# Queries stored in 31 runs with the heads inside, and three small operands kept in PSUM

### Which function is being tuned?

```python
# attention, 8 heads of width 64
a = -sum_w |q[b, s, h, w] - k[b, t, h, w]| / 8            # every query against every key
a = softmax(a with one zero row added, over s)
o = sum over heads of (a @ vf) + (a^T @ vb)
# product keys, per token and head
sim[p] = q_pk[p] @ pk_keys[p]                             # two lists of 64 scores
scores, idx = top_k(sim, 16)                              # in each list
score = scores[0][:, None] + scores[1][None, :]           # 256 pairs
index = idx[0][:, None] + 64 * idx[1][None, :]
final_scores, pk_idx = top_k(score, 16)
ind = take_along_axis(index, pk_idx)                      # rows of the tables
k = einsum(softmax(final_scores), keys_table[ind + 4096 * head])
v = einsum(softmax(final_scores), values_table[ind + 4096 * head])
out = causal_attention(q, k, v) @ Wo
```

### What was edited?

The tile of queries `qp` is stored as 31 x heads x 8 in place of heads x 248. VectorE reads it straight through and writes its ring tile in 31 strided pieces; ScalarE reads it permuted and writes straight; TensorE and the pass that fills `qp` take it with strides. The heads' mask (8 columns), the candidates' codes and the row 0 to 52 of positions move to PSUM, so that the products and comparisons of two tensors that read them take one operand from SBUF and one from PSUM. As the codes lie in bank 6, which the bias row and the values of the block use as well, these come two steps earlier in the first block of an iteration, and the pieces of the choice are spread otherwise. The split of tiles between the engines stays.

```diff
+QA = 31
...
-BIAS_AT, VB_AT = 2, 4
+BIAS_AT, BIAS_AT_FIRST = 2, 0
...
-KEYS_AT = {2: 1, 3: 2, 4: 2, 5: 2, 6: 2, 7: 1, 8: 2, 9: 2, 10: 2, 11: 1}
+KEYS_AT = {2: 1, 3: 2, 4: 1, 5: 2, 6: 2, 7: 2, 8: 2, 9: 2, 10: 2, 11: 1}
 KEYS_EXP, KEYS_TURN = 10, 12
-KEYS_AT_FIRST = {2: 1, 3: 2, 4: 1, 5: 2, 6: 2, 7: 1, 8: 2}
-KEYS_EXP_FIRST, KEYS_TURN_FIRST = 7, 10
+KEYS_AT_FIRST = {4: 2, 5: 2, 6: 2, 7: 2, 8: 2, 9: 1}
+KEYS_EXP_FIRST, KEYS_TURN_FIRST = 8, 10
...
-        qp = sb("qp", [P, H, NW])
+        qp = sb("qp", [P, QA, H, NW // QA])
...
-        cc = e_keys[0:HT, 1024 + H * CAND:1024 + 2 * H * CAND].rearrange("p (h c) -> p h c", h=H)
+        cc = psum[0:HT, 6, 0:H * CAND].rearrange("p (h c) -> p h c", h=H)
+        at_cand = psum[0:HT, 6, H * CAND:H * CAND + CAND]
...
+        own_head = psum[:, 5, 256:256 + H]
...
-                            ins = nc.scalar.activation(d[:, j % RING, g, :], qp[:, :, :].rearrange("p h n -> p (h n)"),
+                            ins = nc.scalar.activation(d[:, j % RING, g, :].rearrange("p (h a b) -> p h a b", h=H, a=QA),
+                                                       qp[:, :, :, :].rearrange("p a h b -> p h a b"),
                                                        ACT.Relu, bias=nx1t[:, k * BT + g * STEPS + j:k * BT + g * STEPS + j + 1])
...
-                                       qp[:, h, :], start=False, stop=False, skip_group_check=True)
+                                       qp[:, :, h, :], start=False, stop=False, skip_group_check=True)
...
-                        if j == BIAS_AT:
+                        if j == bias:
...
-                        if j == VB_AT:
+                        if j == bias + 2:
...
+            ch.link(V.tensor_copy(own_head, con[:, C_M8:C_M8 + H]))
...
-                    own = con[:, C_M8:C_M8 + H].unsqueeze(1).unsqueeze(1)
+                    own = own_head.unsqueeze(1).unsqueeze(1)
...
-                    cn.link(V.tensor_scalar(qp[:, h, :], s_of(h), bq[:, h:h + 1], wk_s[:, 4, h:h + 1],
+                    cn.link(V.tensor_scalar(qp[:, :, h, :], s_of(h).rearrange("p (a b) -> p a b", a=QA), bq[:, h:h + 1], wk_s[:, 4, h:h + 1],
                                             ALU.add, ALU.mult))
...
                 pairs_of(cc, code)
+                cn.link(V.tensor_copy(at_cand, con[0:HT, C_IOTA:C_IOTA + CAND]))
...
-                iota = con[0:HT, C_IOTA:C_IOTA + CAND]
...
                     cn.step(V.tensor_tensor(eq3, kf.unsqueeze(2).to_broadcast([HT, 2 * TOP, CAND]),
-                                            iota.unsqueeze(1).to_broadcast([HT, 2 * TOP, CAND]), ALU.is_equal))
+                                            at_cand.unsqueeze(1).to_broadcast([HT, 2 * TOP, CAND]), ALU.is_equal))
                     cn.step(V.tensor_tensor(eq4, eq4, cc[:, 2 * hg:2 * hg + 2, :].unsqueeze(2)
                                             .to_broadcast([HT, 2, TOP, CAND]), ALU.mult))
...
-                        ins = V.tensor_scalar(d[:, j % RING, g, :], qp[:, :, :].rearrange("p h n -> p (h n)"),
-                                              x1t[:, at + g * STEPS + j:at + g * STEPS + j + 1], 0.0, ALU.subtract, ALU.max)
+                        ins = V.tensor_scalar(d[:, j % RING, g, :].rearrange("p (h a b) -> p a h b", h=H, a=QA),
+                                              qp[:, :, :, :], x1t[:, at + g * STEPS + j:at + g * STEPS + j + 1], 0.0, ALU.subtract, ALU.max)
...
-                    if now and j == BIAS_AT + 1:
+                    if now and j == bias + 1:
...
-                    if now and j == VB_AT + 2:
+                    if now and j == bias + 4:
```

More of the change, by code:

```diff
@@ L137, in end @@
         assert self.n == self.per, (self.sem, self.n)
-TOK_LINKS, PREP_LINKS, BLK_LINKS, POST_LINKS, TOPK_LINKS, TILE_LINKS, SAVE_LINKS = 15, 14, 15, 10, 148, 3, 2
-SETUP_LINKS = 20
+TOK_LINKS, PREP_LINKS, BLK_LINKS, POST_LINKS, TOPK_LINKS, TILE_LINKS, SAVE_LINKS = 15, 14, 15, 10, 149, 3, 2
+SETUP_LINKS = 21
 CREDITED = ("tok_done", "exps_done", "av_ready", "topk_done", "v_ready", "ot_added", "at_read", "sims_read",
@@ L600, in blk @@
                 n, q, tile = BLOCKS * p + k, 4 * (p - 1) + k, tile_at(p, k, near, far)
+                bias = BIAS_AT if k else BIAS_AT_FIRST
                 if now:
```

### What does the profiler show before the change?

How to read it: one execution, slowest core, us unless ns; L and a number is a source line. 1 busy time by engine, 2 the same in 40 slices (tenths; PEclk the granted TensorE clock), 3 DMA queues, 4 the chain that set the end, 5 groups by cost and what they waited for, 6 DMA issues and landing times.

```text
span 6047.4 us, 121479 instructions
## 1 busy us (share of the span) xinstructions
PE 3774.7 (62%) x49160; PEld 2494.0 (41%) x49160; DVE 2889.3 (48%) x9943; ACT 3330.3 (55%) x2902; POOL 4233.0 (70%) x3972
## 2 busy tenths in 40 slices
PE   5965767677656767677656777677666677333223
PEld 3543444444443444444443444444444444222213
DVE  4663555545554555545454555445545555234321
ACT  3645877477636777477746677467746777100000
POOL 0004577777777777777777777777777777777775
PEclk7987888788878888788878888788878888655555
DMA  0001111211121111211121111211121111111111
GB/s 26 2 10 29 35 49 49 58 50 49 49 58 48 49 49 49 59 50 49 49 57 49 49 49 49 60 49 49 49 58 48 49 49 49 53 51 50 50 50 37
DMA packets 144096, 282.11 MB, mean 47 GB/s; under 512 B 74512, under 2 KB 75664, under 8 KB 143504
## 3 DMA queue, kind: packets, MB, share of 16 engines
q0 software_dynamic: 126976, 260.30, 15.2%
q1 hardware_dynamic: 16528, 13.68, 0.7%
HBM read 272.71 MB, written 1.02 MB: 45 GB/s over the span
## 4 chain that ended last, share of the span: by engine, by line
POOL 65%; issue 19%; PE 7%; ACT 4%; DVE 3%; DMA 1%; SPq 0%; POOLq 0%; DVEq 0%; PEldq 0%; ACTq 0%
POOL g_rows L370 65%; PE psum L611 3%; ACT ring L418 3%; PE psum L511 0%; PE psum L691 0%; PE psum L489 0%; PE psum L687 0%; DVE ti L929 0%; SPq L330 0%; PE psum L531 0%; PE psum L696 0%; PE psum L525 0%; DMA g_rows<-in_tables,idx 0%; PE psum L618 0%; DVE at_eq L975 0%
## 5 line engine op out<-in xcount | busy, mean ns | idle before, releaser
L370 POOL DMA_INDIRECT g_rows<-in_tables,idx x3968 | 4232.8, 1067 | 1765.8 <-issue 1682.2
L418 ACT ACTIVATE ring<-qp,nx1t 128x1984 f32<-128x1984 f32 x1580 | 2930.0, 1940 | 266.4 <-DVE vf L900 171.3
L611 PE MATMUL psum<-ring,wpat 128*32 128x248 f32 x32768 | 2148.1, 422 | 589.0 <-ACT ring L418 337.4
L611 PEld LDWEIGHTS psum<-ring,wpat 128*32 128x32 f32 x32768 | 1164.1, 124 | 1461.5 <-issue 438.6
L489 PE MATMUL psum<-g_rows,wz 128*32 128x128 f32 x7936 | 396.0, 354 | 1213.1 <-DMA g_rows<-in_tables,idx 1183.9
L805 DVE COPY acc<-psum 128x128 f32<-128x128 f32 (+1 forms) x256 | 74.0, 289 | 1700.5 <-PE psum L489 1680.8
L489 PEld LDWEIGHTS psum<-g_rows,wz 128*32 128x32 f32 x7936 | 308.5, 141 | 1308.2 <-issue 990.4
L407 ACT ACTIVATE sm<-psum,small 124x124 f32<-124x124 f32 (+1 forms) x256 | 104.0, 411 | 1316.6 <-DVE small L1004 1279.1
L1035 DVE TENSOR_SCALAR ring<-qp,x1t 128x1984 f32<-128x1984 f32 x468 | 569.4, 1249 | 109.4 <-PE psum L611 100.2
L812 DVE COPY kvt<-psum 128x128 f32<-128x128 f32 (+1 forms) x256 | 72.6, 284 | 498.1 <-PE psum L498 462.3
L929 DVE FIND_INDEX8 ti<-tv,e_keys 124x8 uint32<-124x64 f32 (+1 forms) x1536 | 295.8, 215 | 0.2
(11 more groups left out here) (165 smaller groups left out, 3508.6 us busy)
## 6 DMA issues: line engine op xcount, KB each, us to landing
g_rows<-in_tables,idx POOLq DMA_INDIRECT x3968
ring<-in_x SPq DMA_DIRECT2D x32, 279.0 KB
ring<-in_xT SPq DMA_DIRECT2D x8, 128.0 KB
out_h<-outb SPq DMA_DIRECT2D x32, 31.0 KB
wqh<-in_wqvT SPq DMA_DIRECT2D x2, 128.0 KB, 2.8
wvf<-in_wqvT SPq DMA_DIRECT2D x2, 128.0 KB, 2.8
wvb<-in_wqvT SPq DMA_DIRECT2D x2, 128.0 KB, 2.7
wqo<-in_wqT SPq DMA_DIRECT2D x2, 128.0 KB, 2.9
```

The source lines that it names most:

```text
L370: nc.gpsimd.indirect_dma_start(g_rows[:, u % SLOTS, i, :], None, tables, bass.IndirectOffsetOnAxis(idx[:, t, at_tok:at_tok + 1], 0))\
L418: ins = nc.scalar.activation(d[:, j % RING, g, :], qp[:, :, :].rearrange("p h n -> p (h n)"), ACT.Relu, bias=nx1t[:, k * BT + g * STEPS + ...
L611: ins = mm(s_of(h, slice(32 * g, 32 * g + 32)), wpat[:, h, 15 - j:47 - j], d[:, j % RING, g, h * NW:h * NW + NW], start=(j == 0 and h % 2 ...
```

### How fast was the old version?

| | before |
|---|---|
| median of the timed runs, us | 6062.45 |
| the profiled execution's own time, us | 6049.37 |
| its span, us | 6047.4 |
| GpSimd (POOL) busy, us | 4233.0 (70%), 3968 indirect DMAs |
| TensorE (PE) busy, us | 3774.7 (62%) |
| ScalarE (ACT) busy, us | 3330.3 (55%) |
| VectorE (DVE) busy, us | 2889.3 (48%) |
| chain that ended last | POOL 65%, issue 19%, PE 7%, ACT 4%, DVE 3% |

### What was expected?

The prediction took GpSimd, issuing DMAs without a pause, to bound the kernel from some 640 us on. It summed 6062 - 390 (gain) + 98 (slower tiles) = 5770 us, between 5680 and 5890 us.

### Faster or slower?

The kernel now needs 5.0% less time.

The kernel after takes 5757.55 us, the median of four runs (5752.47 to 5763.78), against 6061.11 us before: a ratio of 0.9497 with a 95% interval of 0.9483 to 0.9511, 304 us less.

The account below looks back on a forecast made before the run.

Parts of the forecast that it names:

- VectorE holds GpSimd up in two ways: GpSimd's DMA instructions: those meeting a rectified tile last 1.68 us, those meeting the comparison 1.78, undisturbed ones 0.94.
- The side forecast: Whole kernel, if the tiles kept the double rate: no price but half the gain, near 5860 us.
- The reason behind it: VectorE passes reading SBUF twice or at double rate were taken to keep GpSimd out until they end.
- 31 pieces take the tile out of the double rate: VectorE's rectified tile: an odd count against one straight run should give single rate, about 2.2 us instead of 1.21.
- The size of the gain: GpSimd's DMAs: 65 us per full iteration, some 390 in six, perhaps 70 in partial ones; 85% counted, -390 us.
- The price: VectorE's slower tiles in pair 0's iteration, which has no gathers: 11 us per two steps against 7.47, +98 us.
- GpSimd stays the bound: Later iterations: ScalarE and TensorE have about a third of an iteration to spare, so GpSimd still bounds the kernel.
- The way to a slower kernel: GpSimd held by VectorE's writes or anything else that stays: only the price left, about 6160 us; chance of slower 0.06.

### Why was the prediction right?

The main cause: GpSimd's indirect DMAs set the pace from the iteration of pair 2 on, and VectorE held their instructions up. With the change GpSimd's time for the same 3968 DMAs fell from 4232.8 to 3775.3 us. The mean instruction went from 1067 to 951 ns, and a full iteration from 687 to 628 us on average. The kernel went from 6061.11 to 5757.55 us. The prediction was 5770 us.

**That VectorE holds GpSimd up in two ways** was right for both. With the rectified tiles alone back at the double rate (62 pieces in place of 31), GpSimd's work grew by 195 us and the kernel took 5790.71 us. With only the comparison's positions and the product's codes back in SBUF, it grew by 244 us and the kernel took 5974.93 us. With both undone it took 6046.38 us, against 6060.41 for the kernel before timed beside it. The two make up nearly all; the mask in PSUM, the new order and the layout as such are worth about 14 us together. The side forecast, near 5860 us if the tiles kept the double rate, was 70 us too long: it gave the operands in PSUM half the gain, and with these alone the kernel took 5790.71 us, 270 us less than before.

The reason behind it, a pass that reads SBUF twice or at the double rate, is supported within one trace. With the operands back in SBUF, all 243 DMA instructions that began under a comparison or a product ended 0.81 to 0.83 us after that pass, so GpSimd was indeed kept out until it ended. All 121 that began under the sum that follows, equally long and with one SBUF operand, lasted 0.94 to 0.96 us, and so did those under a tile at the single rate, which is on VectorE for 2.26 us. No run separates a read port from other ways in which the second stream could hold GpSimd, so the port itself is argued and not shown. The Trainium skill, in "SBUF — State Buffer", section "Who interferes with whom", states that a VectorE instruction in a mode with two ports contends with GpSimd for a pair of ports that they share, and that one with two SBUF inputs contends with a GpSimd instruction that reads SBUF. The traces agree for both kinds, if an indirect DMA, which takes its row numbers from a tile in SBUF, counts as one that reads. The same section infers that descriptor generation escapes the two-input kind, and for indirect DMAs the measurement decides: these instructions did not escape it, 1.65 against 0.94 us. A plain DMA was not tried.

**That 31 pieces take the tile out of the double rate** was right: 2268 ns in place of 1249, against 1251 with 62 pieces. Going head by head through the same layout gave 1248. The Trainium skill, in "VectorE: DVE Perf Modes", section "Mode 2×_2P — use both read ports for one tensor", wants the outermost count even, or odd and equal on both sides. The runs agree on the even counts. As the program writes them, source and destination both have 31 outermost, which that rule would admit, and the pass ran at the single rate; the prediction took the source as one straight run, and whether that is why 31 fails was not tried separately.

**The size of the gain** was put at 390 us, 85% of an estimate of 460. Measured without the price, as the kernel whose tiles run at the double rate in the iteration of pair 0 alone, it is 6060.41 - 5629.35 = 431 us. The discount was too large: GpSimd's work fell by 457 us, nearly the whole estimate, since the mean DMA ended at 951 ns, 7 above the undisturbed 944, and 431 us of it reached the end.

**The price**, the slower tiles of pair 0's iteration, was put at 98 us. Giving these tiles alone their double rate back took the kernel from 5757.55 to 5629.35 us: the price is 128 us. The term counted VectorE's tiles alone: 3.5 us for two steps (11 in place of 7.47), times 28, which is seven pairs of steps in each of four blocks, or 24.5 us a block. A block grew by 31.5 us (77.7 to 109.2). What the term left out is TensorE, which now waits for the slower tiles: its mean granted clock over such a block fell from 0.98 of the upper level (2.4 GHz) to 0.88, with stretches at the lower (1.2 GHz), and its 1164 matmuls were busy for 81.7 us in place of 70.3. VectorE in turn waits for TensorE between steps, 0.87 to 2.28 us at a time, and has the block's small passes to make (0.68 and 0.88 us beside the tiles). How far the clock matters is seen where only the operands went back to SBUF: with tiles as slow, but 0.90 of the clock, the block took 105.8 us, and the iteration 13 us less. No run holds the clock fixed, so how the 30 us divide stays open. The eighth pair of steps, the first of a block, was counted as free without a reason, and is not: its five tiles now end at 214.14 us and the pass behind them starts at once, where it used to wait 2.96 us for TensorE.

The two misses have opposite signs (41 us too little gained, 30 us too little paid), so it is partly luck that the sum lies only 12 us off.

**That GpSimd stays the bound** held, but barely. In a full iteration after the change it idles 5.4 us beyond the gaps that follow every DMA, and 496 DMAs at 1.25 us make 620 of the 628 us. Yet its share of the chain fell from 65% to 31%, and the two repairs do not quite add up: the operands in PSUM alone shorten a full iteration by 34 us from 687, the slower tiles alone by 30, and both together by 58; why is not shown. The third of an iteration that ScalarE and TensorE seemed to have to spare was read from busy times, which do not show how long the chain through these engines is.

**The way to a slower kernel**, that GpSimd is held by something that stays, is refuted by the 457 us less of GpSimd: the comparison and the product write as much as before, and the DMA instructions under them now last 0.94 us.

### What carries over to other kernels?

Where GpSimd's DMA instructions set the pace, look at the longest of them and at what VectorE runs at that moment: the cure can be a VectorE pass that is slower or no faster by itself. Move one of two SBUF operands to PSUM, which made no pass longer here, and give up the double rate only in stretches where GpSimd works and VectorE has time. In this kernel the slower form, used also where no gathers run, cost 128 of the 431 us that could be gained, and going through the same tile in another order of its dimensions there won them back.

### What did the runs show of the hardware that was not expected?

VectorE hardly ever pays for the conflict: the comparison takes 1920 ns on average where it holds GpSimd up and 1915 where it does not, and the product 1925 and 1920. The loss stands on GpSimd's side, in instructions of 1.65 to 1.78 us in the rows shown, and up to 2.6 us elsewhere in these traces, in place of 0.94.

The two kinds of pass hold GpSimd differently. Of 25 DMA instructions that began less than 0.6 us ahead of a comparison with two SBUF operands in the trace of before, 24 lasted 0.94 to 0.99 us and one 1.03, though they ran into it; only those that began under it were held. Of 80 that began less than 0.6 us ahead of a tile at the double rate, 70 were held, until 0.12 us after the tile.

The rate of this one-input pass of 1984 elements hangs on how its dimensions are cut and not on whether they are strided: 1251 ns in 62 pieces of 4, 2268 ns in 31 pieces of 8, 1248 ns head by head over the latter layout. ScalarE's pass over the permuted tile takes the same time either way: 1940 ns before, 1941 in 31 pieces, 1942 in 62.
